# The first expert stage of a one-launch hybrid layer: the shared expert's hidden rows scaled ahead of their square, and x and the shared sums accumulated in the output banks

## The chip, the cores and the metric

The kernel runs on one Trainium2 chip, on all 8 NeuronCores at once. Each core computes one sequence of 256 tokens of width 128, with the same weights, and the cores exchange nothing. The metric is the device time of the slowest core in microseconds; several executions are timed and their median is quoted.

## The reference, cut to what matters

A layer of four parts runs one after the other, each on the layer-normalised stream and each added to it: attention A with 16 heads, a mixture of experts (MoE), attention B, and the same mixture of experts again.

```python
x = x + attn_a(layernorm(x))
x = x + ffn(layernorm(x))          # the stage that is changed
x = x + attn_b(layernorm(x))
x = x + ffn(layernorm(x))

# ffn, xf: 256 x 128, 8 experts, top 2, hidden 176
scores = sigmoid(xf @ gate_w.T)
_, sel = top_k(scores + expert_bias, 2)
h  = relu((xf * score)_bf16 @ w_up[e].T) ** 2         # for both chosen experts e
routed = h_bf16 @ w_down[e].T
hs = relu(xf @ shared_w_up.T) ** 2                    # shared expert, float32
out = sum of both routed + hs @ shared_w_down.T
```

Here xf is (x - mean) * rstd, with one rstd (the inverse deviation) for each token. The kernel never multiplies xf by rstd for the shared expert: relu(a*rstd)^2 is relu(a)^2 * rstd^2 for a positive rstd, so the factor can be applied later.

## The kernel before, in words

**Layout.** A sequence is two tiles (t = 0, 1) of 128 tokens. `x` holds tokens on partitions. The normalised stream is turned by TensorE into `tT`, with features on partitions and 256 tokens in the free dimension. The hidden width of 176 is 128 plus a rest of 48, which is padded to 64 (`DH`).

**Order of work.** Every engine has its program written out by hand, and semaphores join them. There is no planner: what stands earlier in an engine's code runs earlier. The first expert stage is `experts(0)`, written once for each engine; attention A is before it, attention B (`norm_moments(2)` on) after it. TensorE also runs `spin(n)`: n matmuls on a tile of zeros whose results nobody reads, at places where it would otherwise sit idle.

**First expert stage, TensorE's order.**

1. Transposes of `x` (L1100) with 3 spins, two products with the gate weights (`s_logits`) with 3 spins behind the first, transposes of `normed` (L1108), 3 spins.
2. `up_shared(0)` and `up_shared(1)`: the shared expert's up projection in float32, 256 columns each, into bank `two[:, 0]` and `two[:, 1]`; the second one has only 48 rows that are not zero.
3. `spread(k)` (L1129): 16 transposes that lay each expert's gate weight of each token over all 128 partitions. VectorE multiplies them with `tT` into `xsT` (L637, L640), four groups.
4. `up(i)`: six units of the routed up projection in bf16. Units 1 to 4 (128x128 weights) are two experts each; units 5 and 6 hold the rests of four experts each, in two column halves of 64. ScalarE applies relu to each unit (`hr`, L827), and VectorE squares it (`hq`, L651). Between them stand `down_shared(0)` and `down_shared(1)`, the shared expert's down projection into `ring[0]`.
5. Six groups of four bf16 matmuls, one for each unit, sum into the output banks `tr` and `yb`. Ahead of the fourth stands `add_x`: x times the identity, into the same banks.

**How the shared expert's result and x come in.** ScalarE applies relu to both shared parts (`sr`, L824). GpSimd squares them (`sq2`, L368). TensorE projects down into `ring[0]`. VectorE multiplies by rstd squared (`rstd2`, made by GpSimd at L360) and adds to `x` (L647), after the third `hq`. Then `add_x` takes this `x` into the output banks.

**What follows.** VectorE takes the statistics of the output banks (L658, L660), and GpSimd computes rstd (L305), the start of attention B. ScalarE copies the banks to `x` (L835). The fourth part (`experts_ungated`) uses the same `sdn` weights with its own code.

**Loads.** `sdn` is fetched by SP's queue at L275, behind `late` and `wout`, and before SP waits for `half` and issues 16 loads of `wdn_wide`.

Of the kernel before, what the change touches and what calls it, by code (L numbers as in the profile page):

```python
# [6 lines left out]
P = 128  # L7
CORES, SEQ, DIM = 8, 256, 128
TILES = SEQ // P
HEADS, DH = 16, 64  # L10
# [66 lines left out]
SPINS_SIMS, SPINS_LATE = 4, 14  # L77

UNITS = [1, 2, 5, 3, 4, 6]
SHARED_AT, ADD_X_AT = 3, 3  # L80

GRAN = 16
CHUNKS = HID // GRAN
# [6 lines left out]
def hybrid_layer(nc, x_in, head_in, kvw_in, wq_in, wout_in, late_in, half_in, sdn_in, out):  # L90
    ctx = ExitStack()
    with ctx:
# [6 lines left out]
        def sem(name):  # L99
# [35 lines left out]
            sem(n) for n in ("load_down", "down_cast", "up_mixed", "xb", "plain", "gates", "rstd2")]  # L135
        s_up_block, s_gated, s_hq_block = [[sem(f"{name}{u}") for u in range(len(BLOCK_UNITS))]
                                           for name in ("up_block", "gated", "hq_block")]
        s_x_shared = [sem(f"x_shared{t}") for t in range(TILES)]
        s_b_q_psum, s_b_k_psum, s_b_v_psum, s_b_qT, s_b_kT, s_b_v = [
            sem(n) for n in ("b_q_psum", "b_k_psum", "b_v_psum", "b_qT", "b_kT", "b_v")]  # L140
        s_b_sim, s_b_min, s_b_exp, s_b_pT_psum, s_b_pT0, s_b_pT1, s_b_pT2, s_b_rsum, s_b_z = [
# [93 lines left out]
        hr = sb("hr", [P, 12, SEQ], BF16)  # L235
        hq = sb("hq", [P, 12, SEQ], BF16)
        sr = sb("sr", [P, 2, SEQ])
        sq2 = sb("sq2", [P, 2, SEQ])
        qTb = sb("qTb", [P, SEQ])
        kTb = sb("kTb", [P, SEQ])  # L240
# [25 lines left out]
        @block.sync  # L266
        def _(sp):
            sp.dma_start(x[:, 0], x_in[0:P]).then_inc(s_ld_x[0], 16)
            for g in (0, 1, 3):
                cols = slice(g * QCOLS, (g + 1) * QCOLS)  # L270
                sp.dma_start(wq[:, cols], wq_in[:, cols]).then_inc(s_ld_wq[g], 16)
            sp.wait_ge(s_ld_wq[QUADS - 1], 16)
            sp.dma_start(late[:], late_in).then_inc(s_ld_late, 16)
            sp.dma_start(wout[:], wout_in).then_inc(s_ld_wout, 16)
            sp.dma_start(sdn[:], sdn_in).then_inc(s_ld_sdn, 16)  # L275
            sp.wait_ge(s_ld_half, 16)
            for e in range(EXPERTS):
                main, rest = HALF_AT["wdn"][0] + e * DIM, HALF_AT["wdn_rest"][0] + e // 2 * DIM
                rows = slice(e * GRAN, (e + 1) * GRAN)
                sp.dma_start(wdn_wide[rows, 0:MAIN_CHUNKS, :],  # L280
                             half_in[:, main:main + DIM].rearrange("(j r) m -> r j m", r=GRAN)).then_inc(s_ld_down, 16)
                sp.dma_start(wdn_wide[rows, MAIN_CHUNKS:, :],
                             half_in[e % 2 * DH:e % 2 * DH + REST, rest:rest + DIM].rearrange("(j r) m -> r j m", r=GRAN)).then_inc(s_ld_down, 16)
            for t in range(TILES):
                sp.wait_ge(s_x[t], 4)
            sp.dma_start(out.rearrange("(t p) d -> p t d", p=P), x[:]).then_inc(s_stored, 16)
            sp.wait_ge(s_stored, 16)

        @block.gpsimd
        def _(pool):  # L290
# [64 lines left out]
            def experts(n):  # L355

                pool.wait_ge(s_rstd, 1 + 2 * n)
                for dst, factor in ((rstd_half, 0.5), (rstd_neghalf, -0.5)):
                    nc.gpsimd.tensor_scalar(dst[:], rstd[:], factor, None, ALU.mult).then_inc(s_factors, 1)
                nc.gpsimd.tensor_tensor(rstd2[:], rstd[:], rstd[:], ALU.mult).then_inc(s_factors, 1)  # L360
                pool.wait_ge(s_factors, 3 * n + 2)
                for t in range(TILES):
                    pool.wait_ge(s_tanh, TILES * n + t + 1)
                    nc.gpsimd.tensor_scalar(score[:, t], th[:, t], rstd_neghalf[:, t:t + 1], rstd_half[:, t:t + 1],
                                            ALU.mult, ALU.add).then_inc(s_score, 1)
                for k in range(2):
                    pool.wait_ge(s_relu_shared, 2 * n + k + 1)
                    nc.gpsimd.tensor_tensor(sq2[:, k], sr[:, k], sr[:, k], ALU.mult).then_inc(s_sq_shared, 1)  # L368

            def experts_ungated():  # L370
                for t in range(TILES):
# [20 lines left out]
        def _(dve):  # L392
# [203 lines left out]
            def experts(n, order=range(TILES)):  # L596
# [43 lines left out]
                        last = tt(xsT[:, 2 * k:2 * k + 2, :], g, tT[:].unsqueeze(1).to_broadcast([P, 2, SEQ]), ALU.mult)  # L640
                    last.then_inc(s_xsT, 1)
                for i, u in enumerate(UNITS):
                    if i == SHARED_AT:
                        dve.wait_ge(s_factors, 3 * n + 3)
                        dve.wait_ge(s_shared_psum, n + 1)
                        for t in range(TILES):
                            nc.vector.scalar_tensor_tensor(x[:, t], ring[0][:, t * P:(t + 1) * P], rstd2[:, t:t + 1], x[:, t],  # L647
                                                           op0=ALU.mult, op1=ALU.add).then_inc(s_x_shared[t], 1)
                    dve.wait_ge(s_relu, 6 * n + i + 1)
                    h = hr[:, 2 * u - 2:2 * u, :]  # L650
                    tt(hq[:, 2 * u - 2:2 * u, :], h, h, ALU.mult).then_inc(s_hq, 1)  # L651
# [91 lines left out]
        def _(act):  # L743
# [69 lines left out]
            def experts(n):  # L813
                for t in range(TILES):
                    act.wait_ge(s_xT_psum, t + 1)
                    activate(xT[:, t * P:(t + 1) * P], ring[t][:, 0:P], ACT.Copy, scale=0.5).then_inc(s_xT, 1)  # L816
                act.wait_ge(s_rstd, 1 + 2 * n)

                for t in range(TILES):
                    act.wait_ge(s_centred, TILES * n + t + 1)  # L820
                    activate(th[:, t], centred[:, t], ACT.Tanh, scale=rstd[:, t:t + 1]).then_inc(s_tanh, 1)
                for k in range(2):
                    act.wait_ge(s_up_shared, 2 * n + k + 1)
                    activate(sr[:, k], two[:, k, 0:SEQ], ACT.Relu).then_inc(s_relu_shared, 1)  # L824
                for i, u in enumerate(UNITS):
                    act.wait_ge(s_up, 6 * n + i + 1)
                    activate(hr[:, 2 * u - 2:2 * u, :], UP_BANKS[i].rearrange("p (a b) -> p a b", a=2), ACT.Relu).then_inc(s_relu, 1)  # L827
# [48 lines left out]
        def _(pe):  # L876
# [148 lines left out]
                    last.then_inc(s_y_psum[t], 1)  # L1025

            def add_x(stage, t):
                mm(y_banks[stage][t], ident, x[:, t], False, False)

            pe.wait_ge(s_idle, 1)  # L1030
            spin(SPINS_START)
# [64 lines left out]
            def experts(n, order=range(TILES)):  # L1096
                stage = 1 + 2 * n
                for t in order:
                    pe.wait_ge(s_x[t], stage)
                    nc.tensor.transpose(ring[t][:, 0:P], x[:, t], ident).then_inc(s_xT_psum, 1)  # L1100
                    spin((SPINS_X, 0)[t], tr)
                for t in order:
                    pe.wait_ge(s_xT, t + 1)
                    mm(ring[2 + t][:, 0:EXPERTS], xT[:, t * P:(t + 1) * P], lt("gate")).then_inc(s_logits, 1)
                    spin((SPINS_HOP, 0)[t], tr)
                for t in order:
                    pe.wait_ge(s_centre[t], stage)
                    nc.tensor.transpose(ring[t][:, 0:P], normed[:, t], ident).then_inc(s_tT_psum, 1)  # L1108
                spin(SPINS_NORM, tr)

                def up_shared(k):
                    mm(two[:, k, 0:SEQ], sup[:, k, :], tT[:]).then_inc(s_up_shared, 1)

                def down_shared(k):
                    pe.wait_ge(s_sq_shared, 2 * n + k + 1)
                    for t in range(TILES):

                        last = mm(ring[0][:, t * P:(t + 1) * P], sq2[:, k, t * P:(t + 1) * P], sdn[:, k, :], k == 0 and t == 0, k == 1)
                    if k == 1:
                        last.then_inc(s_shared_psum, 1)  # L1120


                def spread(k):
                    for e in (2 * k, 2 * k + 1):
                        for t in range(TILES):
                            if e == 0:
                                pe.wait_ge(s_gate_w, TILES * n + t + 1)
                            at = (e % 2) * SEQ + t * P if k else t * P
                            last = nc.tensor.transpose((ring[k] if e != 1 else ring[3])[:, at:at + P], gate_w[:, t, e:e + 1].to_broadcast([P, P]), ident)  # L1129
                        last.then_inc(s_g_psum, 1)  # L1130
# [25 lines left out]
                spread(2)  # L1156
                if n == 0:
                    pe.wait_ge(s_ld_half, 16)
                    pe.wait_ge(s_ld_sdn, 16)
                pe.wait_ge(s_relu_shared, 2 * n + 1)  # L1160
                up(0)
                spread(3)
                pe.wait_ge(s_relu_shared, 2 * n + 2)
                up(1)
                up(2)
                down_shared(0)
                up(3)
                down_shared(1)
                up(4)
                up(5)  # L1170
                for i, u in enumerate(UNITS):
                    if i == ADD_X_AT:
                        for t in range(TILES):
                            pe.wait_ge(s_x_shared[t], n + 1)
                            add_x(stage, t)
                    pe.wait_ge(s_hq, 6 * n + i + 1)
                    for t in range(TILES):
                        for j in (2 * u - 2, 2 * u - 1):
                            last = mm(y_banks[stage][t], hq[:, j, t * P:(t + 1) * P], wdn[:, j, :],
                                      i == 0 and j == 2 * u - 2, i == 5 and j == 2 * u - 1)  # L1180
                        if i == 5:
                            last.then_inc(s_y_psum[t], 1)

# [178 lines left out]
```

## Time and profile before

| | |
|---|---|
| median of 3 runs | 71.26 us (70.70 to 71.57) |
| the profiled execution | 70.7 us |
| its span, slowest core (core 5) | 68.2 us |
| spans of the other cores | 66.9 to 67.6 us |
| busy in the span | TensorE 88%, VectorE 65%, ScalarE 48%, GpSimd 37% |
| the stage of the change | 38.1 to 48.5 us |

The span runs from the first to the last instruction of the slowest core; 2.5 us of the execution's time lie around it. In the rows, PE is TensorE's matmuls, PEld its weight loads, DVE VectorE, ACT ScalarE, POOL GpSimd and SP the queue of SyncE. A float32 matmul shows as two instructions, a float32 transpose or a bf16 matmul as one. The durations of matmuls contain their pipeline, so the pitch from one start to the next is what the engine spends on one.

### The profile page before, as it was taken

The numbers are of one execution on the slowest core, as the hardware profiler recorded it, in microseconds if no ns is written. First come the engines' busy times: TensorE is split into PE (matmuls) and PEld (weight loads), VectorE is DVE, ScalarE is ACT, GpSimd is POOL, SyncE is SP. The second block draws the span as 40 slices with busy tenths as digits, with TensorE's granted clock in tenths as the row PEclk, the third lists the DMA queues.
The fourth block names the chain that finished last, engine by engine and source line by source line (L and its number), as shares of the span: only waits on it lengthen the run. The fifth ranks groups of instructions, "written<-read, shape, count | busy, mean of one in ns | idle before, by whom it ended". The sixth has DMA issues, their size and how long they took to land.

```text
span 68.2 us, 1586 instructions; the slowest of 8 cores (66.9 to 68.2 us)
## 1 busy us (share of the span) xinstructions
PE 60.3 (88%) x580; PEld 48.4 (71%) x580; DVE 44.6 (65%) x148; ACT 32.8 (48%) x82; POOL 25.3 (37%) x57
## 2 busy tenths in 40 slices
PE   3989999799789979999999999999978999899720
PEld 2547997688387867898899876887946965777410
DVE  0074168689768599758754696999643529869830
ACT  0442024894963997994000144287232453467700
POOL 5400419595996812991000078300030002429100
PEclk9999999999999999999999999999999999999999
DMA  0947299999222343200000000000000000000002
GB/s 0 146 101 255 64 304 240 161 158 161 39 61 54 100 84 81 61 0 0 0 10 0 0 0 10 0 0 10 0 0 0 0 0 0 0 0 0 0 0 77
DMA packets 3671, 3.71 MB, mean 54 GB/s; under 512 B 464, under 2 KB 3280, under 8 KB 3664
## 3 DMA queue, kind: packets, MB, share of 16 engines
q1 hardware_dynamic: 2944, 2.37, 13.5%
q0 software_dynamic: 144, 0.85, 8.5%
q10 hardware_dynamic: 576, 0.40, 2.8%
q8 instruction: 4, 0.07, 0.5%
q14 instruction: 3, 0.02, 0.1%
HBM read 4.34 MB, written 0.13 MB: 66 GB/s over the span
## 4 chain that ended last, share of the span: by engine, by line
PE 58%; DVE 14%; POOL 7%; ACT 7%; issue 5%; DMA 4%; DVEq 0%
PE ring L878 26%; PE two L878 14%; DMA x_sb<-in_x 4%; PE yb L878 4%; ACT hq L870 4%; PE ring L1129 3%; PE tr L878 3%; POOL rn L319 2%; POOL rstd L305 2%; PE tr L996 2%; DVE ss L485 2%; DVE q L507 2%; PE tr L920 2%; PE ring L1042 1%; DVE hv L718 1%
## 5 line engine op out<-in xcount | busy, mean ns | idle before, releaser
L878 PE MATMUL ring<-idle 128*128 128x256 bf16 x53 | 9.6, 329 | 1.5 <-DVE idle L422 1.1
L305 POOL TENSOR_TENSOR rstd<-mv,neghalf 128x2 f32<-128x2 f32 x3 | 2.2, 734 | 22.2 <-DVE mv L407 22.2
L878 PEld LDWEIGHTS ring<-idle 128*128 128x128 bf16 x53 | 5.8, 116 | 3.5 <-DVE idle L422 1.1
L319 POOL TENSOR_TENSOR rn<-ss,neghalf 128x8 f32<-128x8 f32 x4 | 6.6, 1643 | 3.0 <-DVE ss L494 3.0
L878 PE MATMUL two<-vals,p 128*64 128x65 f32 x192 | 6.5, 224 | 0.7 <-POOL p L330 0.7
L878 PEld LDWEIGHTS two<-vals,p 128*64 128x64 f32 x192 | 6.0, 138 | 1.2 <-issue 1.0
L783 ACT ACTIVATE p<-ring,shift 128x508 f32<-128x508 f32 x8 | 5.1, 684 | 2.5 <-PE ring L878 2.5
L878 PE MATMUL ring<-q,k_hi 128*128 128x508 f32 (+3 forms) x14 | 5.2, 382 | 0.6 <-issue 0.5
L330 POOL TENSOR_SCALAR_AFFINE_SELECT p<-p 128x128 f32<-128x128 f32 (+1 forms) x16 | 4.3, 292 | 3.7 <-ACT p L783 3.5
L878 PE MATMUL ring<-q,k_lo 128*128 128x508 f32 (+3 forms) x14 | 4.8, 364 | 0.0
L878 PE MATMUL ring<-wout,oT 128*128 128x128 f32 x32 | 4.3, 281 | 0.0
L816 ACT ACTIVATE xT<-ring 128x128 f32<-128x128 f32 x2 | 0.6, 278 | 7.7 <-PE ring L1100 7.7
L878 PEld LDWEIGHTS ring<-wout,oT 128*128 128x128 f32 x32 | 3.8, 191 | 0.2
L878 PE MATMUL tr<-idle 128*128 128x256 bf16 x24 | 3.6, 272 | 0.0
L507 DVE TENSOR_TENSOR q<-tr,q 64x512 fp32r<-64x512 f32 x4 | 2.8, 689 | 1.1 <-ACT q L772 1.1
L507 DVE TENSOR_TENSOR q<-yb,q 64x512 fp32r<-64x512 f32 x4 | 2.8, 689 | 1.0 <-ACT q L772 0.9
L878 PEld LDWEIGHTS ring<-q,k_hi 128*128 128x128 f32 (+1 forms) x14 | 2.5, 181 | 1.2 <-issue 0.8
L485 DVE TENSOR_REDUCE ss<-qsq 128x8 f32<-128x512 f32 x3 | 2.0, 679 | 1.9 <-ACT qsq L765 1.9
L527 DVE COPY oT<-tr 128x508 f32<-128x508 f32 x3 | 2.1, 684 | 1.7 <-PE tr L996 1.7
L521 DVE TENSOR_TENSOR on<-two,rd 128x256 f32<-128x256 f32 x8 | 3.0, 420 | 0.1
L827 ACT ACTIVATE hr<-two 128x512 bf16<-128x512 f32 x4 | 2.3, 596 | 1.6 <-PE two L878 1.5
L343 POOL DMA_DIRECT2D half<-in_half x1 | 0.8, 771 | 5.3 <-DMA wq<-in_wq 5.3
(243 smaller groups left out, 155.0 us busy)
## 6 DMA issues: line engine op xcount, KB each, us to landing
half<-in_half POOLq DMA_DIRECT2D x1, 832.0 KB, 10.9
wout<-in_wout SPq DMA_DIRECT2D x1, 512.0 KB, 10.4
wdn_wide<-in_half SPq DMA_DIRECT2D x8, 64.0 KB, 2.3
late<-in_late SPq DMA_DIRECT2D x1, 396.0 KB, 3.0
wq<-in_wq SPq DMA_DIRECT2D x3, 128.0 KB, 4.6
wdn_wide<-in_half SPq DMA_DIRECT2D x8, 24.0 KB, 2.4
kvw<-in_kvw ACTq DMA_DIRECT2D x1, 129.5 KB, 4.8
wq<-in_wq ACTq DMA_DIRECT2D x1, 128.0 KB, 5.1
```

Source lines behind the costliest of these rows:

```text
L305: nc.gpsimd.tensor_tensor(rstd[:], mv[:, :, 1], neghalf[:, 0:TILES], ALU.pow).then_inc(s_rstd, 1)
L319: nc.gpsimd.tensor_tensor(rn[:, g].rearrange("p t h -> p (t h)"), ss[:, g, 1].rearrange("p t h -> p (t h)"), neghalf[:], ALU.pow).then_inc ...
L330: last = nc.gpsimd.affine_select(out=part, in_=part, compare_op=ALU.is_ge, fill=0.0, base=base, pattern=[[0, 2], [step, n]], channel_multi ...
L485: nc.vector.tensor_reduce(ss[:, g, 0].rearrange("p t h -> p (t h)"), qsq[:, g].rearrange("p (h d) -> p h d", d=DH), AX.X, ALU.add).then_in ...
L507: last = tt(q2[other, 2 * g:2 * g + 2, s, :], src[own], q2[own, 2 * g:2 * g + 2, s, :].bitcast(F32), ALU.subtract)
L521: last = tt(on[:, g, t], heads_out[:, t, :, 0:DH], rd[:, g, t].unsqueeze(2).to_broadcast([P, 4, DH]), ALU.mult)
L527: nc.vector.tensor_copy(oT[:, 2 * g:2 * g + 2, 0:MAIN], tr[:, 0:2 * MAIN].rearrange("p (j q) -> p j q", j=2)).then_inc(s_oT, 1)
L783: activate(p0[:, job[1]], src[:, 0:2 * MAIN].rearrange("p (s q) -> p s q", s=2), ACT.Exp, bias=shift[:]).then_inc(s_exp, 1)
L827: activate(hr[:, 2 * u - 2:2 * u, :], UP_BANKS[i].rearrange("p (a b) -> p a b", a=2), ACT.Relu).then_inc(s_relu, 1)
L870: activate(hq[:, BLOCK_UNITS[u][0]:BLOCK_UNITS[u][-1] + 1, :], hv[:, BLOCK_UNITS[u][0]:BLOCK_UNITS[u][-1] + 1, :], ACT.Square).then_inc(s_ ...
L878: return nc.tensor.matmul(out_, lhsT, rhs, start=start, stop=stop, skip_group_check=True)
L1129: last = nc.tensor.transpose((ring[k] if e != 1 else ring[3])[:, at:at + P], gate_w[:, t, e:e + 1].to_broadcast([P, P]), ident)
```

## The change

The shared expert's up projection is followed by a multiplication of its relu with rstd, laid out over rows, before the square. For this TensorE makes `ring[3][:, 0:384]`, two transposes and two 64-column matmuls of the broadcast rstd, and ScalarE copies it to the new tile `rstd_rows`. The second shared part (48 rows of 128) is folded: tile 0 in partitions 0 to 63, tile 1 in partitions 64 to 127, 128 columns. Both down projections and x go straight into the output banks, x first, in place of six spins. GpSimd no longer makes `rstd2` here, VectorE no longer adds to `x` here, `up(3)` and `up(4)` stand before `down_shared(0)` and `down_shared(1)`, and `sdn` is loaded by three DMAs, with the rest in both halves.

```diff
@@ SP
-            sp.dma_start(sdn[:], sdn_in).then_inc(s_ld_sdn, 16)
+            sp.dma_start(sdn[:, 0], sdn_in[:, 0]).then_inc(s_ld_sdn, 16)
+            for at in (0, DH):
+                sp.dma_start(sdn[at:at + DH, 1], sdn_in[0:DH, 1]).then_inc(s_ld_sdn, 16)
@@ GpSimd, experts
-                nc.gpsimd.tensor_tensor(rstd2[:], rstd[:], rstd[:], ALU.mult).then_inc(s_factors, 1)
-                pool.wait_ge(s_factors, 3 * n + 2)
+                pool.wait_ge(s_factors, 2)
...
-                for k in range(2):
-                    pool.wait_ge(s_relu_shared, 2 * n + k + 1)
-                    nc.gpsimd.tensor_tensor(sq2[:, k], sr[:, k], sr[:, k], ALU.mult).then_inc(s_sq_shared, 1)
+                pool.wait_ge(s_spread, 1)
+                for k, at, n_cols in ((0, 0, SEQ), (1, SEQ, P)):
+                    pool.wait_ge(s_relu_shared, k + 1)
+                    r = sr[:, k, 0:n_cols]
+                    nc.gpsimd.tensor_tensor(r, r, rstd_rows[:, at:at + n_cols], ALU.mult).then_inc(s_scaled, 1)
+                    pool.wait_ge(s_scaled, k + 1)
+                    nc.gpsimd.tensor_tensor(sq2[:, k, 0:n_cols], r, r, ALU.mult).then_inc(s_sq_shared, 1)
@@ VectorE, experts
-                    if i == SHARED_AT:
-                        dve.wait_ge(s_factors, 3 * n + 3)
-                        dve.wait_ge(s_shared_psum, n + 1)
-                        for t in range(TILES):
-                            nc.vector.scalar_tensor_tensor(x[:, t], ring[0][:, t * P:(t + 1) * P], rstd2[:, t:t + 1], x[:, t],
-                                                           op0=ALU.mult, op1=ALU.add).then_inc(s_x_shared[t], 1)
@@ ScalarE, experts
-                for k in range(2):
-                    act.wait_ge(s_up_shared, 2 * n + k + 1)
-                    activate(sr[:, k], two[:, k, 0:SEQ], ACT.Relu).then_inc(s_relu_shared, 1)
+                act.wait_ge(s_spread_psum, 1)
+                nc.scalar.copy(rstd_rows[:], ring[3][:, 0:SEQ + P]).then_inc(s_spread, 1)
+                for k, n_cols in ((0, SEQ), (1, P)):
+                    act.wait_ge(s_up_shared, k + 1)
+                    activate(sr[:, k, 0:n_cols], two[:, k, 0:n_cols], ACT.Relu).then_inc(s_relu_shared, 1)
@@ TensorE, experts
-                mm(y_banks[stage][t], ident, x[:, t], False, False)
+                mm(y_banks[stage][t], ident, x[:, t], True, False)
...
-                    spin((SPINS_X, 0)[t], tr)
+                    spin((SPINS_X, 0)[t], two[:, 0])
...
-                    spin((SPINS_HOP, 0)[t], tr)
+                    if t == 0:
+                        add_x(stage, 0)
...
-                spin(SPINS_NORM, tr)
+                add_x(stage, 1)
+                pe.wait_ge(s_centred, TILES)
+                pe.wait_ge(s_rstd, 1)
+                for t in order:
+                    nc.tensor.transpose(ring[3][:, t * P:(t + 1) * P], rstd[:, t:t + 1].to_broadcast([P, P]), ident)
+                for t in order:
+                    last = mm(ring[3][t * DH:(t + 1) * DH, SEQ:SEQ + P], rstd[:, t:t + 1].to_broadcast([P, DH]), ident)
+                last.then_inc(s_spread_psum, 1)
 
                 def up_shared(k):
-                    mm(two[:, k, 0:SEQ], sup[:, k, :], tT[:]).then_inc(s_up_shared, 1)
+                    if k == 0:
+                        last = mm(two[:, 0, 0:SEQ], sup[:, 0, :], tT[:])
+                    else:
+                        for t in range(TILES):
+                            last = mm(two[t * DH:(t + 1) * DH, 1, 0:P], sup[:, 1, 0:DH], tT[:, t * P:(t + 1) * P])
+                    last.then_inc(s_up_shared, 1)
 
                 def down_shared(k):
-                    pe.wait_ge(s_sq_shared, 2 * n + k + 1)
+                    pe.wait_ge(s_sq_shared, k + 1)
                     for t in range(TILES):
-                        last = mm(ring[0][:, t * P:(t + 1) * P], sq2[:, k, t * P:(t + 1) * P], sdn[:, k, :], k == 0 and t == 0, k == 1)
-                    if k == 1:
-                        last.then_inc(s_shared_psum, 1)
+                        if k == 0:
+                            mm(y_banks[stage][t], sq2[:, 0, t * P:(t + 1) * P], sdn[:, 0, :], False, False)
+                        else:
+                            rows = slice(t * DH, (t + 1) * DH)
+                            mm(y_banks[stage][t], sq2[rows, 1, 0:P], sdn[rows, 1, :], False, False)
...
+                        if e == 1:
+                            pe.wait_ge(s_spread, 1)
...
-                    pe.wait_ge(s_ld_sdn, 16)
+                    pe.wait_ge(s_ld_sdn, 16 * 3)
...
                 up(2)
+                up(3)
                 down_shared(0)
-                up(3)
+                up(4)
                 down_shared(1)
-                up(4)
                 up(5)
                 for i, u in enumerate(UNITS):
-                    if i == ADD_X_AT:
-                        for t in range(TILES):
-                            pe.wait_ge(s_x_shared[t], n + 1)
-                            add_x(stage, t)
```

## Rows read from the trace of the kernel before

**Rows 1.** The page's first line.
```profile
span 68.2 us, 1586 instructions; the slowest of 8 cores (66.9 to 68.2 us)
```

**Rows 2.** Chain of waits, 36 to 54 us (start, us, what).
```profile
40.81 0.21 POOL rstd L360
41.02 0.66 POOL score L364 x2
...
41.71 0.26 DVE gate_w L628 x2
...
48.54 0.30 DVE stats L658
```

**Rows 3.** Timeline of TensorE, 38.5 to 53 us (start, us, instruction).
```profile
40.20 0.49 PE L878 MATMUL tr<-idle 128*128 128x256 bf16 x3
40.79 1.13 PE L878 MATMUL two<-tT,late 128*128 128x256 f32 x4
42.02 1.50 PE L1129 MATMUL ring<-shift_ident,gate_w 128*128 128x128 f32 x12
...
44.40 0.41 PE L878 MATMUL ring<-xsT,half 128*64 128x256 bf16 x4
44.73 0.71 PE L878 MATMUL ring<-sdn,sq 128*128 128x128 f32 x4
45.28 0.38 PE L878 MATMUL ring<-xsT,half 128*128 128x256 bf16 x2
45.50 0.61 PE L878 MATMUL ring<-sdn,sq 128*128 128x128 f32 x4
45.95 0.72 PE L878 MATMUL two<-xsT,half 128*128 128x256 bf16 x6
46.60 0.29 PE L878 MATMUL tr<-half,hq 128*128 128x128 bf16 x2
...
47.28 0.44 PE L878 MATMUL tr<-x_sb,shift_ident 128*128 128x128 f32 x2
...
47.78 0.28 PE L878 MATMUL tr<-half,hq 128*128 128x128 bf16 x2
...
48.23 0.28 PE L878 MATMUL tr<-half,hq 128*128 128x128 bf16 x2
```

**Rows 4.** Timeline of TensorE in attention A, 29.3 to 31.3 us.
```profile
29.67 1.62 PE L878 MATMUL two<-vals,p 128*64 128x65 f32 x48
```

**Rows 5.** Timelines of ScalarE, then VectorE, in the stage.
```profile
41.52 0.81 ACT L824 ACTIVATE sr<-two 128x256 f32<-128x256 f32 x2 [0.66 <-PE two L878]
...
46.37 1.08 ACT L827 ACTIVATE hr<-two 128x512 bf16<-128x512 f32 x2
...
41.48 0.16 DVE L624 MATCH_REPLACE8 marked<-top,biased 128x14 f32<-128x14 f32 x1
...
43.20 1.88 DVE L640 TENSOR_TENSOR xsT<-ring,tT 128x512 bf16<-128x512 f32 x3
...
46.23 0.61 DVE L647 SCALAR_TENSOR_TENSOR x_sb<-ring,rstd,x_sb 128x128 f32<-128x128 f32 x2
46.76 1.16 DVE L651 TENSOR_TENSOR hq<-hr 128x512 bf16<-128x512 bf16 x3
```

**Rows 6.** Groups of ScalarE, then GpSimd, 38 to 49 us (xcount | busy us, mean ns).
```profile
L827 ACT ACTIVATE hr<-two 128x512 bf16<-128x512 f32 x4 | 2.3, 596 | 1.6 <-PE two L878 1.5
...
L368 POOL TENSOR_TENSOR sq<-sr 128x256 f32<-128x256 f32 x2 | 1.2, 610 | 0.3 <-ACT sr L824 0.3
```

**Rows 7.** The stage in two windows (busy us of each engine, clock, DMA).
```profile
38.00:42.00 4.00, 3.82 (x26) 2.65 (x25) 3.64 (x22) 1.48 (x6) 2.05 (x7) 1.00 0.01 2
42.00:48.50 6.50, 6.48 (x69) 5.49 (x70) 5.23 (x13) 3.70 (x7) 1.17 (x2) 1.00 0.01 4
```

**Rows 8.** Timeline of SP's queue, 0 to 40 us.
```profile
8.02 0.43 SPq L275 DMA_DIRECT2D sdn<-in_sdn  x1
18.67 0.33 SPq L280 DMA_DIRECT2D wdn_wide<-in_half  x1
```

More of the change, by code:

```diff
@@ L79 @@
 UNITS = [1, 2, 5, 3, 4, 6]
-SHARED_AT, ADD_X_AT = 3, 3
 GRAN = 16
@@ L137, in hybrid_layer @@
                                            for name in ("up_block", "gated", "hq_block")]
-        s_x_shared = [sem(f"x_shared{t}") for t in range(TILES)]
+        s_spread_psum, s_spread, s_scaled = sem("spread_psum"), sem("spread"), sem("scaled")
         s_b_q_psum, s_b_k_psum, s_b_v_psum, s_b_qT, s_b_kT, s_b_v = [
@@ L237, in hybrid_layer @@
         sr = sb("sr", [P, 2, SEQ])
+        rstd_rows = sb("rstd_rows", [P, SEQ + P])
         sq2 = sb("sq2", [P, 2, SEQ])
@@ L1179, in experts @@
                             last = mm(y_banks[stage][t], hq[:, j, t * P:(t + 1) * P], wdn[:, j, :],
-                                      i == 0 and j == 2 * u - 2, i == 5 and j == 2 * u - 1)
+                                      False, i == 5 and j == 2 * u - 1)
                         if i == 5:
```

## The prediction, made before the changed kernel ran

> **What bounds the kernel now.** I read first the page's first line, then the chain of waits through the stage, then the timelines of the engines in it. The span is 68.2 us of an execution of 70.7 us, so 2.5 us lie around it [rows 1]. The chain shows a front part ruled by the gate: GpSimd squares rstd at 40.81, makes the two scores from 41.02 on, and VectorE makes the gate weights at 41.71 [rows 2]. TensorE starts the gate transposes at 42.02, and from there it never rests until the first output bank is done and VectorE takes its statistics at 48.54 [rows 2, 3]. The window from 42.0 to 48.5 has TensorE busy for 6.48 of 6.50 us [rows 7]. So up to 42.02 the gate sets the time, and after it the count of TensorE's columns does. The reader is also to see who comes close behind: ScalarE's last two relus run from 46.37 to 47.45, VectorE's last square ends at 47.92 [rows 5], and TensorE's last group starts at 48.23 [rows 3]. Only 0.3 us lie between that square and the group that needs it. That is the ceiling on what taking work off TensorE alone can give.
>
> **Ahead of the gate transposes.** Removed on GpSimd: one operation of 0.21 us between rstd and the scores [rows 2]. The scores then end near 41.50 and not at 41.68, but VectorE's last match ends at 41.64 [rows 5], so the gate weights come at about 41.64: 0.07 us earlier.
>
> TensorE gets more real work here. `add_x` stands in the place of six spins. The first one costs about 0.28, against 0.33 for three spins, and delays nothing. The second starts at 40.20 like the spins did, and takes to about 40.48. Then, in order, with pitches from the rows:
> - Two transposes of rstd, 0.11 each: 12 gate transposes take 1.50, less 0.27 of pipeline, over 11 pitches [rows 3]. To 40.70. Their wait for rstd ends at about 40.37, hidden.
> - The pair of 64-column matmuls. Changing between 128-column and 64-column form leaves a gap: 4 column matmuls start at 44.40 and the next instruction at 44.73, which is 0.33 for 0.22 of columns, so 0.11 for the change [rows 3]. That the two halves of a pair overlap is in attention A: 48 of them take 1.62 in all, about 0.06 a pair for 65 float32 columns [rows 4]. With 128 columns and two instructions each, 0.22 a pair. To about 41.02.
> - A change back, 0.11, and `up_shared(0)`, 0.43 and up to 0.10 for a weight load that nothing hides (the whole of 4 such instructions takes 1.13 where their columns are 0.86 and the pipeline the rest [rows 3]). To 41.55 or 41.65.
> - A change, 0.11, the folded `up_shared(1)` at 0.22 where it was 0.43, a change back, 0.11. To 42.0 or 42.1.
>
> So TensorE, which was done at about 41.76 and waited, is ready about 42.05, and the 0.07 of the gate is lost again. I take the gate transposes at 42.05, 0.03 later than now, with ends 41.95 and 42.15.
>
> ScalarE's copy of 384 columns is not in the trace. Between 256 columns (two in 0.81) and 512 (0.596) it is about 0.49 [rows 5, 6]. It starts when the pair has drained, about 41.2, and ends at 41.7; the gate transpose that reuses `ring[3]` is the third, at 42.27, so 0.5 us hide it. If that cover were gone, each 0.1 would delay all six units. The shared relus queue behind the copy: 41.8 to 42.5, against 41.52 to 42.33 now [rows 5]. The first gives `two[:, 0]` free at 42.2, and `up(0)` wants it at 43.46.
>
> GpSimd has four operations in place of two. At 0.61 for 256 columns [rows 6], and between 0.3 and 0.61 for 128, it takes 1.8 to 2.4 us from 42.2: the first square is there at 43.4, the second by 44.6. Their users come at 45.0 and 45.8. Hidden by 1.2 us or more, and this is the only thing that the added multiplication rests on.
>
> **From the gate transposes to the end.** Counted against now, on TensorE:
> - `add_x` leaves this stretch: 47.28 to 47.78, 0.50 less [rows 3].
> - `down_shared(1)` now takes 45.50 to 45.95, 0.45 [rows 3]. Folded, it is two matmuls in different row halves. No row shows that form. If they overlap as column halves do: 0.22 and up to 0.05 for the weights. If they don't: 0.45. Below the first there is no end, as the moving columns are the same. I take 0.27, by the column pairs, its nearest rows. It adds one change of form, ahead of it, as the one behind it was there for `up(5)` already: 0 to 0.22, taken as 0.11. Net 0.07 less, ends 0.22 less and 0.22 more.
> - `up(3)` and `up(4)` move ahead of the shared projections. No work is added; `up(3)` starts at 44.76 and not 45.28. The inputs are there: the xsT groups end at 43.9, 44.5 and 45.1 [rows 5], and `up(4)` stands at 45.5.
>
> VectorE loses 0.61 us at 46.23 [rows 5]. `x` isn't updated in between, and no wait stands there.
>
> TensorE alone would start the last group at 48.23 + 0.03 - 0.50 - 0.07 = 47.69. What is late next is ScalarE: two relus back to back have a pitch of 0.49 (1.08 less 0.596) [rows 5, 6]. Relu 1 starts at 43.88, the second 0.65 behind, then 45.03, 45.52 and 46.02. The sixth waits for `up(5)`: TensorE starts that at about 46.21 (45.53 for `up(4)`, 0.22, a change, 0.27, a change), and a relu starts some 0.44 after its unit does (45.95 to 46.37 is 0.42 [rows 3, 5]), at 46.65. It ends at 47.24, VectorE's square at 47.70 (0.42 and two hops), and the group starts 0.10 later: 47.80, not 48.23. That is **0.43 us** off the stage. With the row halves one after the other it would be 48.02, 0.21 off. With the early ends everywhere it would be 0.6 off.
>
> Nothing behind the stage is bound to an absolute time: the chain goes on through statistics, rstd and attention B [rows 2], so the gain is carried to the end in full.
>
> **The loads.** SP issues three `sdn` loads for one: two more at 0.43 each, from 8.45 on. SP then waits for `half` until 18.67 [rows 8], so the 16 `wdn_wide` loads behind them aren't moved. The bytes are the same, and the weights are used at 44.73. Nothing.
>
> **A page's rule on the row halves.** The Trainium skill, "TensorE: Matmul & The Clock Gate", What overlaps and what doesn't, says that matmuls in different row groups run side by side, some 4 ns apart. By that the folded pair costs 0.22, and the sum is 0.43 to 0.48; against it the serial end of 0.45 gives 0.21. No row of the kernel before shows it.
>
> **The sum.** 70.7 - 0.43 = 70.3 for the profiled execution. That one was the lowest of the three runs; the median is 71.26, so I forecast 71.26 - 0.43 = **70.8**. Its own range is 70.4 to 71.2.
>
> **The rivals.**
> - *TensorE is late at the gate* (slower). Place: the new block between 40.48 and 42.05. TensorE has 0.26 to spare before 42.02 (it is done at 40.79 + 0.97), and the block adds 0.3 by my sum; it decides from the point where TensorE is not ready at 41.95. For it: three changes of form that I price from one row. Price: if a change costs 0.22, twice what the rows show (45.95 to 46.60 is 0.65 for 0.44 of columns and two changes), and the two float32 pairs take 0.45 each, the gate transposes start at 42.9, 0.9 late; with 0.3 got back behind them the result is 0.3 to 0.6 slower: 71.7. Against it: the pairs overlap in attention A, and one change shows as 0.11 [rows 3, 4].
> - *Nothing moves.* The relu chain of ScalarE takes all: it has 0.15 of slack in the six relus, and if the sixth still starts near 46.86, TensorE's gain is only idle time in front of the last group. The sum is 0.1 to 0.2, and the time 71.1 to 71.2. This needs serial row halves and a late start together.
> - *More than summed*: TensorE's changes hide under weight loads and the end follows at 47.5; 0.7 less, 70.5.
> - *The clock falls.* The trace shows 1.00 (2.4 GHz) through the stage [rows 7], with spins in the front part that are now gone. The Trainium skill, same page, PE-mode transpose, says that transposes do not count as activity as matmuls do, and spins give way to transposes here. If part of the 6.5 us ran at 1.2 GHz, each us of its work would take two: with 3 us of work at that level, 3 us more, 73.8. Against it: 16 transposes fill most of 42.02 to 44.08 now, and the clock stays at 1.00 [rows 3, 7].
> - *The code does less than it says*: every removed and added item stands on its engine, and I see none that is void, except that the GpSimd gain of 0.07 isn't used.
>
> **Chances.** Forecast 0.64; late at the gate 0.13; nothing moves 0.10; more 0.07; clock 0.03; a gain above 2% by something that no row shows 0.03. The three runs spread over 0.9 us, so a median of as many can lie 0.4 to either side. The range takes in the first four, with the bounds of the row halves, and this spread: 70.2 to 71.6. A change of 2%, 1.4 us, is about what a measurement can tell from none: faster by over that 0.06 (the last case, and half of the spread around "more"), slower 0.05 (the clock, and the tail of late at the gate), within it 0.89.
>
> **What would show it.** Right: the gate transposes within 0.1 of 42.02 counted from the same start of the stage; the first output bank 0.2 to 0.5 earlier; a small idle time of TensorE before the last group, ended by VectorE; the two folded matmuls starting within 0.02 of each other. Wrong: idle time of VectorE before its first xsT that grows; `down_shared` waiting for GpSimd's squares; a granted clock under 1.00 between 42 and 48; stages before 38 or behind 48.5 that change in length by more than 0.2, as then something that I have priced at nothing isn't.

## The result, and the profile after

The changed kernel takes **70.56 us** against 71.12 us for the kernel before, medians of 18 runs each. The ratio is 0.9936, with a 95% interval from 0.9906 to 0.9965: 0.46 us faster, between 0.25 and 0.67. I had forecast 0.43 less and 70.8. Some executions of either kernel fall into a slower state: the medians count them, and the ratios and the means further down leave them out (4 of the changed kernel's 18, up to 75.55 us, and one of 111 us of the unfolded kernel with its second projection last). Measured once more, beside 17 runs of the kernel before, the ratio was 0.9975 (0.9948 to 1.0002). The gain is small, and that second interval just reaches no gain at all; the traces show it on every core, with at least 0.22, and what the experiments settle is how it is made up.

The traces allow a finer measure than the runs. Call "the stage" the stretch from VectorE's first statistics of `x` to its statistics of the first output bank `tr`. These are rows of VectorE's timeline, first in the kernel before (the stage's other end is the 48.54 of [rows 2]):

```profile
38.42 0.29 DVE L593 BATCH_NORM_STATS2 stats<-x_sb 128x6 f32<-128x128 f32 x1
...
42.53 0.76 DVE L637 TENSOR_TENSOR xsT<-ring,tT 128x256 bf16<-128x256 f32 x2 [0.58 <-PE ring L1129]
```

and in the changed kernel:

```profile
39.39 0.29 DVE L598 BATCH_NORM_STATS2 stats<-x_sb 128x6 f32<-128x128 f32 x1
...
42.63 0.24 DVE L633 SCALAR_TENSOR_TENSOR gate_w<-marked,score 128x8 f32<-128x8 f32 x2
43.70 0.76 DVE L642 TENSOR_TENSOR xsT<-ring,tT 128x256 bf16<-128x256 f32 x2 [0.83 <-PE ring L1146]
...
46.17 2.03 DVE L650 TENSOR_TENSOR hq<-hr 128x512 bf16<-128x512 bf16 x5
48.40 0.43 DVE L650 TENSOR_TENSOR hq<-hr 128x512 bf16<-128x512 bf16 x1 [0.20 <-ACT hr L828]
49.20 0.30 DVE L657 BATCH_NORM_STATS2 stats<-tr 128x6 f32<-128x128 f32 x1 [0.38 <-PE tr L879]
```

The stage was 48.54 - 38.42 = 10.12 us and is 49.20 - 39.39 = **9.81 us**. Six of the 8 cores agree to 0.01 in the kernel before (the other two have 10.03), and all 8 in the changed one, so a few hundredths can be told apart here, where 18 whole runs leave an interval 0.4 us wide. Behind the stage nothing moved (attention B 8.22 and 8.23, last part 11.46 and 11.43, from the same statistics to the next and to the end). In front of it the cores of one execution differ too much to tell: from a core's first statistics to the start of its stage it is 33.8 to 34.9 us in the kernel before and 34.0 to 35.5 in the changed one. The shown core's stage starts 0.97 later than the other's, 39.39 against 38.42. Of this, 0.42 is there at its first statistics (3.90 against 3.48), for which VectorE waits for the load of `x`; the rest comes in attention A, and its cause isn't shown. All times below of the changed kernel are its own, and 0.97 is taken off where one is laid beside a row of before.

The page of the changed kernel begins:

```profile
span 68.8 us, 1593 instructions; the slowest of 8 cores (66.6 to 68.8 us)
```

TensorE's timeline in the changed kernel answers to [rows 3]:

```profile
41.17 0.39 PE L879 MATMUL yb<-x_sb,shift_ident 128*128 128x128 f32 x2
41.46 0.41 PE L1115 MATMUL ring<-shift_ident,rstd 128*128 128x128 f32 x2
41.79 0.44 PE L879 MATMUL ring<-shift_ident,rstd 128*64 128x128 f32 x4
42.16 1.07 PE L879 MATMUL two<-tT,late 128*128 128x256 f32 x6
43.16 1.52 PE L1146 MATMUL ring<-shift_ident,gate_w 128*128 128x128 f32 x12
...
46.13 0.39 PE L879 MATMUL tr<-sdn,sq 128*128 128x128 f32 x2
46.36 0.39 PE L879 MATMUL yb<-sdn,sq 128*128 128x128 f32 x2
46.58 0.38 PE L879 MATMUL two<-xsT,half 128*128 128x256 bf16 x2
46.89 0.37 PE L879 MATMUL tr<-sdn,sq 64*128 64x128 f32 x1
46.90 0.37 PE L879 MATMUL yb<-sdn,sq 64*128 64x128 f32 x1
...
47.31 0.41 PE L879 MATMUL two<-xsT,half 128*64 128x256 bf16 x4
...
48.67 0.28 PE L879 MATMUL yb<-half,hq 128*128 128x128 bf16 x2
48.88 0.28 PE L879 MATMUL tr<-half,hq 128*128 128x128 bf16 x2
```

Two things are to be seen. **In front**, the gate transposes start 43.16 - 39.39 = 3.77 after the stage's start, where they started 3.60 after it [rows 3]. The gate weights aren't the reason: they are 0.06 earlier now, and VectorE idles 0.83 before its first xsT, not 0.58. TensorE comes late. **Behind**, from the first gate transpose to the statistics it is 6.04 and was 6.52. A pitch of 0.21 stands before the last group (48.67 to 48.88), where two instructions need 0.11: TensorE waits 0.1 for VectorE's last square, and that one for ScalarE's last relu. So 0.48 was won behind and 0.17 lost in front.

ScalarE, then GpSimd, in the changed kernel:

```profile
42.28 0.48 ACT L822 COPY rstd_rows<-ring 128x384 f32<-128x384 f32 x1 [0.44 <-PE ring L879]
42.90 0.66 ACT L825 ACTIVATE sr<-two 128x256 f32<-128x256 f32 x2
...
47.12 1.25 ACT L828 ACTIVATE hr<-two 128x512 bf16<-128x512 f32 x2
```

```profile
43.43 0.72 POOL L371 TENSOR_TENSOR sr<-sr,rstd_rows 128x256 f32<-128x256 f32 x1 [0.83 <-ACT sr L825]
44.23 0.61 POOL L373 TENSOR_TENSOR sq<-sr 128x256 f32<-128x256 f32 x1
44.80 0.46 POOL L371 TENSOR_TENSOR sr<-sr,rstd_rows 128x128 f32<-128x128 f32 x1
45.34 0.40 POOL L373 TENSOR_TENSOR sq<-sr 128x128 f32<-128x128 f32 x1
```

GpSimd's squares are there at 44.84 and 45.74, 1.3 and 1.2 us ahead of the matmuls that read them (46.13, 46.89). The granted clock stayed at 1.00, that is 2.4 GHz, in both windows:

```profile
39.00:42.50 3.50, 3.50 (x28) 2.70 (x26) 3.27 (x20) 1.27 (x5) 1.79 (x5) 1.00 0.01 2
42.50:49.30 6.80, 6.80 (x72) 5.12 (x71) 5.28 (x15) 4.17 (x9) 2.24 (x5) 1.00 0.02 4
```

### The profile page after: what moved, and what is told of

Same layout as the page of the kernel before. It is cut to its first block, busy times and chain, and to the rows that moved or that the text cites. A ratio compares the mean times of both kernels' runs of the same rounds, so it can differ in the third digit from the quotient of the medians.

```text
span 68.8 us, 1593 instructions; the slowest of 8 cores (66.6 to 68.8 us)
## 1 busy us (share of the span) xinstructions
PE 60.8 (88%) x582; PEld 48.4 (70%) x582; DVE 44.2 (64%) x146; ACT 33.0 (48%) x83; POOL 26.1 (38%) x58
## 4 chain that ended last, share of the span: by engine, by line
PE 64%; DVE 12%; ACT 7%; DMA 5%; POOL 4%; issue 4%; DVEq 0%
PE ring L879 26%; PE two L879 16%; DMA x_sb<-in_x 5%; PE yb L879 4%; PE tr L879 4%; ACT hq L871 4%; PE ring L1146 3%; POOL rn L321 2%; PE tr L997 2%; DVE ss L490 2%; DVE q L512 2%; PE tr L921 2%; PE ring L1043 1%; POOL rstd L307 1%; DVE hv L717 1%
## 5 line engine op out<-in xcount | busy, mean ns | idle before, releaser
L879 PE MATMUL two<-wq,xgT 128*128 128x256 f32 x8 | 2.9, 507 | 0.0
```

The costliest lines, as they stand in the source:

```text
L879: return nc.tensor.matmul(out_, lhsT, rhs, start=start, stop=stop, skip_group_check=True)
```

## The experiments

The theory after the first look: from the gate transposes on, TensorE's count and, 0.1 us behind it, the chain of relus and squares set the end; ahead of them TensorE, not the gate, now sets the start. The rivals were that the relus alone set the end, that the fold is a gain, and that GpSimd or VectorE hold something. All stages are medians over the 8 cores of one profiled execution; the versions that are in no row of the table at the end ran only that once.

**x late again.** The part of the change that takes x out of TensorE's full stretch, undone:

```diff
...
-                    if t == 0:
-                        add_x(stage, 0)
+                    spin((SPINS_HOP, 0)[t], two[:, 0])
...
-                add_x(stage, 1)
+                spin(SPINS_NORM, two[:, 0])
...
                 for i, u in enumerate(UNITS):
+                    if i == 3:
+                        for t in range(TILES):
+                            add_x(stage, t)
```

> The changed kernel with one part undone: x goes into the output banks ahead of the fourth group again, the six spins are back in the front part. Measure: the stage, from VectorE's first statistics of x to its statistics of bank tr, 10.12 us before the change and 9.81 with it. Theory (TensorE's count rules from the gate transposes on, with 0.1 us of wait in front of the last group): four float32 instructions, 0.50 us, come back into that stretch, 0.10 of it fills the wait: the last group starts 0.40 later, the stage is 10.21 to 10.27. Rival (the relus and squares set the end, TensorE only waits there): the stage stays within 0.1 of 9.81.

Measured: 10.23 us. TensorE's timeline has the four instructions back, 0.50 from the first to the end of their pitch, and VectorE's statistics at 48.52 with a stage that began at 38.29:

```profile
47.26 0.44 PE L879 MATMUL tr<-x_sb,shift_ident 128*128 128x128 f32 x2
...
47.53 0.39 PE L879 MATMUL yb<-x_sb,shift_ident 128*128 128x128 f32 x2
```

So x in its new place is worth 0.42 of the stage, more than the whole 0.31. The rest of the change, taken together, costs 0.11 as long as x isn't moved.

**Without the fold.** The second shared part is whole again:

```diff
-                for t in order:
-                    last = mm(ring[3][t * DH:(t + 1) * DH, SEQ:SEQ + P], rstd[:, t:t + 1].to_broadcast([P, DH]), ident)
...
-                        for t in range(TILES):
-                            last = mm(two[t * DH:(t + 1) * DH, 1, 0:P], sup[:, 1, 0:DH], tT[:, t * P:(t + 1) * P])
+                    mm(two[:, k, 0:SEQ], sup[:, k, :], tT[:]).then_inc(s_up_shared, 1)
...
-                            rows = slice(t * DH, (t + 1) * DH)
-                            mm(y_banks[stage][t], sq2[rows, 1, 0:P], sdn[rows, 1, :], False, False)
+                        mm(y_banks[stage][t], sq2[:, k, t * P:(t + 1) * P], sdn[:, k, :], False, False)
```

> The changed kernel without the fold: the second shared part has 256 columns and full rows again, up and down, rstd is laid out by two transposes alone, ScalarE copies 256 columns, one sdn load. Theory: the fold costs more in front of the gate transposes (a pair of 64-column matmuls and four changes of form, 0.2 us late) than it saves behind them (in the changed kernel 46.80 to 47.31 passes between up(4) and up(5), unfolded about 0.55). The gate transposes start 0.17 to 0.2 earlier, up(5) loses 0.03 of it; the stage is 9.64 to 9.70, and the time about 0.15 under the changed kernel. Rival (the fold is a gain, as half the columns go): the gate transposes are no earlier and down_shared(1) is 0.2 longer: 9.95 to 10.05.

Measured: **9.59 us**, below the 9.64 to 9.70 that I had expected. The gate transposes start 3.55 after the stage's start, not 3.77. TensorE's timeline of the unfolded version (its stage starts at 38.13):

```profile
40.20 0.41 PE L1113 MATMUL ring<-shift_ident,rstd 128*128 128x128 f32 x2
40.50 1.13 PE L877 MATMUL two<-tT,late 128*128 128x256 f32 x4
41.68 1.50 PE L1133 MATMUL ring<-shift_ident,gate_w 128*128 128x128 f32 x12
...
45.08 0.38 PE L877 MATMUL two<-xsT,half 128*128 128x256 bf16 x2
45.30 0.39 PE L877 MATMUL tr<-sdn,sq 128*128 128x128 f32 x2
45.52 0.39 PE L877 MATMUL yb<-sdn,sq 128*128 128x128 f32 x2
45.84 0.41 PE L877 MATMUL two<-xsT,half 128*64 128x256 bf16 x4
```

From the start of `up(4)` to that of `up(5)` it takes 45.84 - 45.08 = 0.76 whole, and 47.31 - 46.58 = 0.73 folded. Half of the columns saved 0.03 us, as each change of form takes back 0.1. In front, the stretch from the first rstd transpose to the first gate transpose is 1.48 whole and 1.70 folded. The 1.48 hold 0.21 of waiting for the gate (the two up projections start at 40.50 and need 0.97, as in the kernel before, so they are done at 41.47, and the gate transposes start at 41.68), so the fold costs TensorE 0.43 of work there and shows as 0.22. The 0.03 doesn't reach the end: from the first gate transpose to the statistics it is 6.04 in both versions, as the first gate transpose takes 0.16 to the next one behind a change of form, and 0.13 without. So the fold loses 0.22 and wins nothing. The rival falls.

**The old order.** `down_shared(0)` stands ahead of `up(3)` and `down_shared(1)` ahead of `up(4)`, all else as changed.

```diff
                 up(2)
-                up(3)
                 down_shared(0)
-                up(4)
+                up(3)
                 down_shared(1)
+                up(4)
                 up(5)
```

> The changed kernel with down_shared(0) ahead of up(3) and down_shared(1) ahead of up(4), as before the change. Theory (the relu chain of ScalarE is the late one behind TensorE, so the order matters): up(3) 0.55 later, up(4) 0.6 later, relu 5 waits for relu 4: the sixth relu starts 0.3 to 0.35 later, the stage is 10.1 to 10.2. Rival (only TensorE's count matters, and it is the same but for one change of form): 9.81 to 9.95.

Measured: 10.15 us, so the order is worth 0.34 in the changed kernel. The chain of waits leaves TensorE and goes over ScalarE's last two relus and VectorE's last square:

```profile
46.05 0.34 PE two L879 x2
46.39 0.02 issue
46.41 1.09 ACT hr L828 x2
47.51 0.02 issue
47.53 0.44 DVE hq L650
47.97 0.05 issue
48.01 0.30 PE tr L879 x2
```

**The new order alone, in the kernel before.**

> The kernel before the change with the new order of up(3), down_shared(0), up(4), down_shared(1) alone. Theory (TensorE never rests there, so the order of the same work is worth nothing until x has left that stretch): the stage stays at 10.12 within 0.04. Rival (an earlier relu chain is worth something by itself): 9.8 to 10.0.

Measured: 10.04 us, 0.08 less and not nothing. TensorE's timeline, to be laid beside [rows 3]:

```profile
44.24 0.73 PE L878 MATMUL ring<-xsT,half 128*64 128x256 bf16 x6
44.81 0.61 PE L878 MATMUL ring<-sdn,sq 128*128 128x128 f32 x4
45.26 0.38 PE L878 MATMUL two<-xsT,half 128*128 128x256 bf16 x2
45.48 0.61 PE L878 MATMUL ring<-sdn,sq 128*128 128x128 f32 x4
```

From `up(2)` to the first group it was 46.60 - 44.40 = 2.20 [rows 3] and is 46.36 - 44.24 = 2.12 here (46.36 is the first group's start in the same timeline). `down_shared(0)` took 0.55 right behind a change of form and takes 0.45 behind a bf16 matmul of the full form. The weight loads in the traces show why: the first one starts 0.1 ahead of its matmul here (44.71 and 44.81), under the bf16 matmul, and in the kernel before only with it (both at 44.73). My theory had the same work cost the same in either order, and that is wrong by 0.1. The rest, that the order is worth little while x stands in the stretch (0.08 against 0.34), holds.

**GpSimd and VectorE loaded.** One more GpSimd multiplication, then the two VectorE additions back in their old place, each into a spare tile:

```diff
+                    if k == 0:
+                        nc.gpsimd.tensor_tensor(spare[:], rstd_rows[:, 0:SEQ], rstd_rows[:, 0:SEQ], ALU.mult)
```

> The changed kernel with one more GpSimd multiplication of 256 columns, into a tile that nobody reads, ahead of the first scaling of the shared rows. Theory (GpSimd's added work is hidden by more than 1 us): the first square comes 0.6 later, still 0.6 ahead of its user, the stage stays at 9.81 within 0.03. Rival (GpSimd's chain is near the end of its cover): 0.2 to 0.6 longer.

```diff
+                    if i == 3:
+                        for t in range(TILES):
+                            nc.vector.scalar_tensor_tensor(spare[:, t], x[:, t], rstd[:, t:t + 1], x[:, t],
+                                                           op0=ALU.mult, op1=ALU.add)
```

> The changed kernel with VectorE's two additions back in their place behind the third square, writing a tile that nobody reads. Theory (VectorE has room, as its last square waits for the last relu): the fourth square starts about 0.5 later, the sixth at most 0.07 later; the stage, 9.81 with the change, is 9.81 to 9.88. Rival (taking them off VectorE is what lets the end move): 0.2 to 0.5 longer.

Measured: 9.81 and 9.81 us. Both are hidden to 0.01. What the change took off VectorE was worth nothing in itself; what counts is that x no longer waits for it.

**GpSimd's rstd2 back, in both versions.** The square of rstd stands again between the two factors and the scores.

```diff
+                nc.gpsimd.tensor_tensor(rstd2[:], rstd[:], rstd[:], ALU.mult)
                 pool.wait_ge(s_factors, 2)
```

> The changed kernel with GpSimd's square of rstd back between its two factors and the scores; its result is not used. Theory (TensorE is about 0.2 late at the gate transposes, behind gate weights that are ready): the gate weights come 0.06 later and the stage stays at 9.81 within 0.01. Rival (the gate chain still sets the start of the transposes): 9.87.

> The same addition in the unfolded version, whose TensorE has room ahead of the gate transposes. Theory: here the gate weights set the start, so the same 0.06 shows: the stage is 9.64 to 9.66, not 9.59. Rival (GpSimd's operation is hidden behind VectorE's matches in either version): 9.59.

Measured: 9.81 in the changed kernel and 9.64 in the unfolded one. VectorE's and TensorE's timelines of the first (stage from 38.25), then of the second (stage from 39.10):

```profile
41.54 0.24 DVE L634 SCALAR_TENSOR_TENSOR gate_w<-marked,score 128x8 f32<-128x8 f32 x2
...
42.02 1.20 PE L1147 MATMUL ring<-shift_ident,gate_w 128*128 128x128 f32 x9
```

```profile
42.38 0.25 DVE L632 SCALAR_TENSOR_TENSOR gate_w<-marked,score 128x8 f32<-128x8 f32 x2
...
42.70 0.84 PE L1134 MATMUL ring<-shift_ident,gate_w 128*128 128x128 f32 x6
```

The gate weights are at 3.29 and 3.28 in both; the transposes follow 0.48 behind them in the first and 0.32 in the second. This is the cleanest pair of the study: the same 0.2 us operation costs 0.05 where the gate sets the start and nothing where TensorE is late. It also shows which of the two sets it in the changed kernel.

**The second shared projection last.** `down_shared(1)` stands behind `up(5)`, folded and whole:

```diff
                 up(4)
-                down_shared(1)
                 up(5)
+                down_shared(1)
```

> The changed kernel, folded, with down_shared(1) behind up(5). Theory: the sixth relu starts 0.15 earlier, and TensorE, 0.1 in front of its last group now, has the same count: the stage, 9.81 with the change, is 9.70 to 9.76. Rival (the relu chain alone sets the end): 9.66.

> The unfolded version (stage 9.59) with down_shared(1) behind up(5). Theory: the sixth relu then waits only for ScalarE and starts 0.18 earlier, but TensorE stands only 0.09 in front of its last group now, and its count stays the same: the stage is 9.49 to 9.57. Rival (the relu chain alone sets the end): 9.41.

Measured: 9.71 and 9.57 us. The sixth relu starts 0.17 and 0.19 earlier, but only 0.10 and 0.02 reach the end, as TensorE's own count then is the bound; in the whole version a float32 load behind `up(5)`'s column form, which nothing hides, takes most of it back. Both bounds lie within 0.1 of each other.

**The versions in time.** The changed kernel and the unfolded one were timed again, with these expectations:

> The changed kernel again, on the chip on which the experiments ran. The stage is 9.81 again. If the chip matters to nothing but the level, the ratio is 0.991 to 0.997 as before; the version with the old order, 0.34 longer in the stage, gave 0.989 here, so a ratio below that would say that something outside the stage differs between the kernels on this chip.

> The unfolded version again, timed in more rounds beside the version with down_shared(1) last. The stage was 9.59, 0.53 below that of the kernel before; if nothing outside the stage moves, the ratio is 0.9925; the four runs of the first measurement gave 0.984 with a wide interval, and more than 0.9 us of gain would need something outside the stage.

Each ratio is to the runs of the kernel before beside it. The last column is the mean over the same runs of the median core's span, less the same of the kernel before. The lower five rows were timed on one chip. "Changed, again" was meant for that chip, as its expectation says, but ran on another one; so the changed kernel was never timed beside the unfolded one.

| version | stage us | ratio (95%) | spans, less before |
|---|---|---|---|
| changed | 9.81 | 0.9936 (0.9906 to 0.9965) | not available |
| changed, again | 9.81 | 0.9975 (0.9948 to 1.0002) | -0.35 |
| x late | 10.23 | 0.9991 (0.9946 to 1.0036) | +0.17 |
| old order | 10.15 | 0.9893 (0.9851 to 0.9935) | -0.01 |
| unfolded | 9.59 | 0.9843 (0.9767 to 0.9918) | -0.55 |
| unfolded, again | 9.59 | 0.9832 (0.9803 to 0.9862) | -0.50 |
| unfolded, projection last | 9.57 | 0.9854 (0.9813 to 0.9895) | -0.46 |

The changed kernel's second ratio is just above the 0.991 to 0.997 that I had expected. The spans follow the stages to within 0.1: 10.12 to 9.59 is 0.53, and the median core's span falls by 0.50 to 0.55. The ratios don't follow them as well. The unfolded version is faster than the kernel before by 1.1 to 1.2 us in the metric, and the old order by 0.8, though its stage is no shorter than before. The difference lies in what surrounds the longest span: in the kernel before it was 1.7 to 2.8 us, 2.3 to 2.7 on average, in the changed kernel 1.7 to 2.9, 2.2 and 2.5 on average, and in the five other timed sets (x late, old order, unfolded twice, projection last) it was 1.7 to 1.9 in every run. The chip alone doesn't explain it: on the other chip the single executions of the changed kernel with `rstd2` and of the unfolded one with `rstd2` had 2.45 and 1.69. That part is outside every core's trace. I haven't found what sets it, and no edit here explains it. So the unfolded version **beats both kernels** in the stage, by 0.53 us against before and by 0.22 against the change; against before its ratio shows it too, but the other 0.6 us of that ratio was measured twice and isn't explained.

## Why the prediction was right, and where a step missed

The forecast was 0.43 us less, the runs say 0.46 (0.25 to 0.67), and the trace says 0.31. The direction, the range and "within 2%" held. The agreement of 0.43 and 0.46 is partly luck: the stage gives 0.31, and the ratio holds the part around the spans that no trace shows. The 70.8 came out as 70.56 also because the kernel before has a median of 71.12 over 18 runs, and I had started from the 71.26 of three. One of my own signs of being wrong came up: VectorE's idle time before its first xsT grew, from 0.58 to 0.83.

**Missed: the block ahead of the gate transposes.** I put it at 1.57 us, from 40.48 to 42.05, with 42.15 as its late end. It was 1.70, from 41.46 to 43.16, which is 40.49 to 42.19 beside the rows of before. The rivals named this place, and this is the part of that rival that came true, 0.17 late by the stage's clock and not 0.9. The terms: a column pair with the change behind it took 0.37 where I had 0.33, twice, and `up_shared(0)` with its change 0.63 where I had 0.59. The changes themselves were even a little cheaper than priced, 0.09 to 0.10 each. What was too small is the float32 weight load that nothing hides: I had none for the pairs and half of 0.10 for `up_shared(0)`, and it was 0.05 for each pair and the full 0.10. That such a load shows behind a change stood in the rows: `down_shared(0)` took 0.55 behind a change and `down_shared(1)` 0.45 without one [rows 3]. The 0.10 of `up_shared(0)` is no price of the fold, though: its first instruction takes 0.32 to the next, for 0.22 of columns, in all three versions, behind a wait in the kernel before and in the unfolded one (40.79 to 41.11 and 40.50 to 40.82) and behind a change in the changed one.

**Right: x out of the full stretch**, priced at 0.50; undoing it cost 0.42, because 0.1 us of wait was filled by it, as the sum had it too (0.50 + 0.07 off TensorE, but 0.43 in all).

**Right in sum, by two errors: the folded projection.** I took 0.27, with the weight load as at most 0.05, and one change of 0.11, so 0.07 less than before. It took 0.32, as its load showed with the full 0.10, and 0.10 for the change, so 0.03 less. Its halves start 0.01 apart (46.89 and 46.90), so they do run side by side. The Trainium skill, "TensorE: Matmul & The Clock Gate", Part 3: Packing small matmuls, gives about 4 ns from one such tile's start to the next; the trace agrees, with 6 and 7 ns. Against this, `down_shared(0)` took 0.45, where my sum kept its 0.55: the new order hides its load. The order alone gave 0.08 in the kernel before.

**Right: the relus are next.** I put the sixth relu at 46.65 and the last group at 47.80; beside the rows of before they were at 46.80 and 47.91. They are 0.15 and 0.11 later, and the front is 0.14 later than forecast. (The terms that I gave for the start of `up(5)` add up to 46.24, not 46.21.) The wait in front of the last group was 0.1, as expected. I used the new order in this step without pricing it: undone it costs 0.34 in the changed kernel, and alone in the kernel before it is worth 0.08.

**Right: what is hidden.** ScalarE's copy took 0.48 for my 0.49. GpSimd's four operations took 2.3 us, within my 1.8 to 2.4, and 0.6 more of them changed nothing. The gain of 0.06 on the gate's side was lost as said, and the pair of runs with and without it shows why. The clock stayed at 1.00, though the spins had gone for transposes and float32 matmuls, so the case that rested on the Trainium skill's rule on transposes (same page, PE-mode transpose) didn't come about.

**Not in the forecast: that the fold is a loss.** I weighed its pieces one by one and never summed them as one edit. By the prediction's own prices it costs TensorE 0.45 in front (a pair at 0.22 and four changes at 0.44, less 0.21 of columns), where 0.26 were to spare, and 0.09 more ahead of `up_shared(0)`, and gives back 0.07 behind: no gain. In the traces it costs 0.43, where 0.21 were to spare, and gives back nothing.

## What to carry to other kernels

Sum each separable edit on its own, not only the change: here one edit was worth more than the total, and another cost 0.2 us. Tiling two small float32 matmuls into halves of the array saves columns, but here each change of form cost about 0.1 us and left the next float32 weight load in sight (0.05 to 0.10); with 0.2 us of columns saved, two changes use up all of it. And before taking an operation off an engine, ask which of two chains sets the start of the next full stretch: the same 0.2 us on GpSimd was worth 0.05 in one version and nothing in the other.

## What the runs showed of the hardware that I had not expected

- A GpSimd multiplication of 256 float32 columns took 0.72 us with two different inputs, written over one of them, and 0.61 with the same one twice, written to another tile; with 128 columns it was 0.46 and 0.40. The extra one of the experiment, `rstd_rows` with itself, took 0.61 as well. Which of the two differences counts isn't shown.
- The first float32 weights behind a change of form were never loaded ahead: 0.05 us more for a pair of 64-column matmuls and for a transpose, 0.10 for a matmul with 128 columns of weights. The same 0.10 shows without a change behind a wait (`up_shared(0)`). Behind a bf16 matmul of the same form the same projection pays nothing.
- The device time less the longest span was 1.7 to 1.9 us in all runs of five timed sets, and anything from 1.7 to 2.9 in the kernel before and in the changed one. It is as large as the effects studied here. What decides it is open.
